# Two activation buffers, new engine orders, and stores issued by GpSimd in an RWKV-plus-MoE kernel

### Which function is being tuned?

```python
xx = concat([zeros, x[:, :-1]], 1) - x
xxx = x + xx * maa_x
lora = tanh(xxx @ maa_w1).reshape(B, T, 5, 32)
mw, mk, mv, mr, mg = einsum('btfd,fdc->fbtc', lora, maa_w2)
xw = x + xx * (maa_w + mw)          # and so xk, xv, xr, xg
r, k, v = xr @ Wr, xk @ Wk, xv @ Wv
g = tanh(xg @ gate_w1) @ gate_w2
wdec = exp(-exp(time_decay + tanh(xw @ decay_w1) @ decay_w2))
y = wkv6(r, k, v, wdec, u)          # S = w*S + k v ; y = r (S + u k v)
yn = groupnorm(y) * ln_g + ln_b
x = layernorm(x + (yn * g) @ Wo)
# experts
xn = x / rms(x) * norm_weight
logits = xn @ router_weight.T + router_bias
probs = softmax(logits)
_, idx = top_k(logits.T, capacity)  # each expert takes 512 tokens
...
x = layernorm(x + moe(x))
```

### Which lines change?

`xT` gets two buffers, so the load for sequence n waits for the last reader of n-2. The stores of the table rows and logits go from SyncE to GpSimd, as a piece after the four tail pieces of the round. The orders of TensorE, ScalarE and VectorE are new. The buffer `ysq` becomes a view of `yn`, and the waits for the two are changed to fit.

```diff
 TURNS = {
-    "pe": "FBFBFFBFFBTFTBFTFBTFFBFFBFBBTBTBTLTLF",
-    "act": "TFFFTBTBBFFBFFBTTTTTFTFFLTLF",
-    "dve": "FBFFFBBFFBTTBTBTBFTFBBTBTBTFFBTBFPPFTLTFL",
-    "pool": "TTTT",
-    "sp": "ISXK",
+    "pe": "FBFBBFFFBTFTFBTFFBFTBFFBFBBBTLTBTLFTF",
+    "act": "TFTFBTFBBFFBFBFTTTTTLTFFLFTF",
+    "dve": "FBBFBFFTTFFBBTTBBTFTBFBBTBTBFTBPPFFFFLLTT",
+    "pool": "TTTTS",
+    "sp": "IXK",
 }
...
-        xT = sb("xT", [P, HP, T + 1])
+        xT = sb("xT", [P, 2, HP, T + 1])
...
-        ysq = sb("ysq", [P, 2, CH * HP, N])
+        ysq = yn[:, :, :].rearrange("p c (q g i) -> p (c q g i)", q=2, i=N).rearrange("p (q g i) -> p q g i", q=2, i=N)
...
             def load_xT(n):
-                me.need("dve", "front", "xv", n - 1)
-                sp.dma_start(xT[:, :, 1:T + 1], xT_dram[:, :, n * T:n * T + T]).then_inc(xT_in, 16)
+                me.need("dve", "front", "xv", n - 2)
+                sp.dma_start(xT[:, n % 2, :, 1:T + 1], xT_dram[:, :, n * T:n * T + T]).then_inc(xT_in, 16)
...
-            rounds(TURNS["sp"], K=stack, I=xT_ahead, X=load_xtok, S=store)
-            sp.wait_ge(table_out, 16 * NB)
-            sp.wait_ge(logits_out, 16 * CH * NB)
+            rounds(TURNS["sp"], K=stack, I=xT_ahead, X=load_xtok)
...
-            rounds(TURNS["pool"], T=tail)
+            def store(n):
+                me.need("act", "tail", "xn3", n)
+                me.need("dve", "tail", "probs", n)
+                pool.dma_start(io["table"][n * T:n * T + T, :].rearrange("(c p) d -> p c d", p=P), table[:, :, :])\
+                    .then_inc(table_out, 16)
+                me.need("act", "tail", "lg", n)
+                for c in range(CH):
+                    pool.dma_start(io["logitsT"][:, n * T + c * P:n * T + c * P + P], lt[c * 32:c * 32 + E, :])\
+                        .then_inc(logits_out, 16)
+                yield
+
+            rounds(TURNS["pool"], T=tail, S=store)
+            pool.wait_ge(table_out, 16 * NB)
+            pool.wait_ge(logits_out, 16 * CH * NB)
...
             def tail(n):
-                me.need("dve", "tail", "ssq1", n - 1)
+                me.need("pe", "tail", "zt1", n - 1)
...
-                me.need("pe", "tail", "zt1", n - 1)
+                me.need("dve", "tail", "ssq1", n)
```

More of the change, by code:

```diff
@@ L88 @@
 TURNS = {
-    "pe": "FBFBFFBFFBTFTBFTFBTFFBFFBFBBTBTBTLTLF",
-    "act": "TFFFTBTBBFFBFFBTTTTTFTFFLTLF",
-    "dve": "FBFFFBBFFBTTBTBTBFTFBBTBTBTFFBTBFPPFTLTFL",
-    "pool": "TTTT",
-    "sp": "ISXK",
+    "pe": "FBFBBFFFBTFTFBTFFBFTBFFBFBBBTLTBTLFTF",
+    "act": "TFTFBTFBBFFBFBFTTTTTLTFFLFTF",
+    "dve": "FBBFBFFTTFFBBTTBBTFTBFBBTBTBFBTPPFFFFLLTT",
+    "pool": "TTTTS",
+    "sp": "IXK",
 }
@@ L760, in _ @@
             v = nc.vector
-            v.memset(xT[:, :, 0:1], 0.0).then_inc(zeros_ready, 1)
+            v.memset(xT[:, :, :, 0:1], 0.0).then_inc(zeros_ready, 1)
             v.memset(zero[:, :], 0.0).then_inc(zeros_ready, 1)
@@ L791, in pre @@
                 me.need("dve", "front", "m_v1", n - 1)
-                me.did(v.tensor_tensor(xx[:, :, :], xT[:, :, 0:T], xT[:, :, 1:T + 1], ALU.subtract), "pre", "xx")
+                me.did(v.tensor_tensor(xx[:, :, :], xT[:, n % 2, :, 0:T], xT[:, n % 2, :, 1:T + 1], ALU.subtract), "pre", "xx")
                 yield
@@ L797, in pre @@
                     me.did(v.scalar_tensor_tensor(xxx[:, hp, :], xx[:, hp, :], col(MAA["x"], hp),
-                                                  xT[:, hp, 1:T + 1], ALU.mult, ALU.add), "pre", f"xxx{hp}")
+                                                  xT[:, n % 2, hp, 1:T + 1], ALU.mult, ALU.add), "pre", f"xxx{hp}")
                 yield
@@ L825, in front @@
                     me.need("dve", "front", f"m_{f}1", n)
-                    me.did(v.tensor_tensor(mix[f][:, :, :], mix[f][:, :, :], xT[:, :, 1:T + 1], ALU.add), "front",
+                    me.did(v.tensor_tensor(mix[f][:, :, :], mix[f][:, :, :], xT[:, n % 2, :, 1:T + 1], ALU.add), "front",
                            f"x{f}")
```

### What did one profiled run look like?

One profiled execution on the slowest core, in us unless ns is written; L12 is line 12 of the kernel. 1 busy time (PEld: TensorE's weight loads), 2 busy tenths in 40 slices (PEclk: granted clock), 3 DMA queues, 4 the chain that ended last, 5 costly groups with the idle time before them and its releaser, 6 DMA issues. The chain is left out here.

```text
span 1548.2 us, 40257 instructions
## 1 busy us (share of the span) xinstructions
PE 1170.9 (76%) x17494; PEld 868.7 (56%) x17494; DVE 1043.4 (67%) x2274; ACT 721.2 (47%) x1218; POOL 409.6 (26%) x367
## 2 busy tenths in 40 slices
PE   4798789789789878978987863120999999999800
PEld 1355566456456556645645652120898888888800
DVE  5648767667767767876776642776676766767468
ACT  1244354345336426434543532440656657566326
POOL 4001001001001100100110111203567667677322
PEclk8989999899899989999999965555999999999955
DMA  4111221220221221122022001703356556465385
GB/s 99 43 32 36 63 58 30 58 63 25 58 72 31 47 68 50 38 58 68 20 58 72 18 15 44 290 0 108 86 136 174 150 133 179 121 167 161 40 261 187
DMA packets 96034, 132.22 MB, mean 85 GB/s; under 512 B 12913, under 2 KB 75505, under 8 KB 95345
## 3 DMA queue, kind: packets, MB, share of 16 engines
q1 hardware_dynamic: 72432, 91.09, 20.0%
q0 software_dynamic: 14912, 30.16, 8.4%
q10 hardware_dynamic: 8512, 8.39, 1.6%
HBM read 77.43 MB, written 35.39 MB: 73 GB/s over the span
## 5 line engine op out<-in xcount | busy, mean ns | idle before, releaser
L607 POOL TENSOR_TENSOR yrs<-yvar,neghalf 128x8 f32<-128x8 f32 x32 | 57.3, 1808 | 552.9 <-DVE yvar L900 552.9
L822 DVE SCALAR_TENSOR_TENSOR mix<-FB,cols,xx 128x512 f32<-128x512 f32 x160 | 112.6, 746 | 94.3 <-PE FB L352 94.3
L303 PEld LDWEIGHTS LV<-R,K 64*32 64x32 f32 x9728 | 110.3, 115 | 82.0 <-issue 49.5
L1560 PE MATMUL YB<-w2h,hh 128*128 128x256 f32 x512 | 144.1, 281 | 0.0
L1560 PE MATMUL YB<-w2l,hh 128*128 128x256 f32 x512 | 142.8, 279 | 0.0
L1560 PE MATMUL YB<-w2h,hl 128*128 128x256 f32 x512 | 142.8, 279 | 0.0
L352 PE MATMUL FB<-loras,w2s 128*128 128x512 f32 x160 | 73.5, 546 | 91.2 <-DMA loras<-lora_l 76.0
L303 PE MATMUL LV<-R,K 64*32 64x32 f32 x9728 | 124.0, 211 | 24.3 <-issue 15.5
L1341 POOL DMA_INDIRECT tmp_acc<-yg,tokadd x64 | 111.9, 1749 | 41.9 <-DVE yg L1467 23.6
L1449 DVE TENSOR_TENSOR hl<-hid,hh 128x512 fp32r<-128x512 f32 x128 | 86.2, 694 | 47.9 <-ACT hh L1397 47.8
L645 ACT ACTIVATE dg<-FB 128x512 f32<-128x512 f32 x16 | 9.6, 598 | 206.6 <-PE FB L373 206.6
(11 more groups left out here) (242 smaller groups left out, 2837.1 us busy)
## 6 DMA issues: line engine op xcount, KB each, us to landing
fw<-in_fc1T SPq DMA_DIRECT2D x16, 1024.0 KB, 8.5
fw<-in_fc2T SPq DMA_DIRECT2D x16, 1024.0 KB, 10.5
tmp_table<-table SPq DMA_DIRECT2D x16, 544.0 KB, 3.2
tmp_acc<-zeros POOLq DMA_DIRECT2D x4, 2080.0 KB, 17.5
xT<-in_xT SPq DMA_DIRECT2D x16, 512.0 KB, 3.9
loras<-lora_h SPq DMA_DIRECT2D x128, 64.0 KB, 2.4
loras<-lora_l SPq DMA_DIRECT2D x128, 64.0 KB, 2.0
xtok<-in_x SPq DMA_DIRECT2D x16, 512.0 KB, 4.7
```

Of the source, the lines that this page charges most:

```text
L303: ins = mm(LV[s0:s0 + w, par, o:o + w], k[i, hp, t0 + s0:t0 + s0 + w], r[i, hp, t0 + tt:t0 + tt + w], start=True, stop=True, tile_position ...
L607: me.did(g.tensor_tensor(yrs[:, j, :], yvar[:, j, :], neghalf[:, :], ALU.pow), "tail", f"yr{j}")
L822: me.did(v.scalar_tensor_tensor(mix[f][:, hp, :], bank[:, :], col(MAA[f], hp), xx[:, hp, :], ALU.add, ALU.mult), "front", f"m_{f}{hp}")
L1560: ins = mm(YB[j // 2][:, half:half + C], h_[:, f, slots], w[:, f, :], start=(f == 0 and i == 0 and j % 2 == 0), stop=(f == FT - 1 and i == 2),
```

### How fast was the old version?

| | before |
|---|---|
| time, median of 3 runs | 1539.56 us (1538.17 to 1556.99) |
| the profiled execution | 1550.0 us, its span 1548.2 us |
| TensorE busy over the span | 1170.9 us (76%) |
| VectorE busy | 1043.4 us (67%) |
| ScalarE busy | 721.2 us (47%) |
| GpSimd busy | 409.6 us (26%) |
| from 115 to 850 us: TensorE, VectorE, ScalarE, GpSimd busy | 625.29, 533.93, 338.27, 73.27 us of 735 |
| from 115 to 850 us: granted TensorE clock | 0.93 |

### Did it help?

The changed kernel takes 1586.18 us (median of 4 runs, 1571.17 to 1598.14) against 1538.98 us before. The changed kernel is slower by 2.7%.

A forecast was written before the change was run, and what follows sets the result against it. The prediction took TensorE as nearly always busy in the attention round: 20.7 - 17 - 1.9 = 1.8 us gained per round, less than 1 if gaps add up, some 15 rounds, 15 to 27 us; 1518 us, range 1485 to 1548.

The forecast's parts named there:

- The step that failed: Attention round: 20.7 us to the first transpose of yn would shrink; the rest, about 34 us of TensorE work, would stay.
- The wait for the LoRA rows: Start of each attention round: TensorE's wait for stacked LoRA rows, 72.7 us in 15 waits over 750 us, would mostly go.
- The new gaps: TensorE at two consecutive levels and before k0: new gaps could cut the 1.8 us gain per round to less than 1.
- The end of the stage: End of the attention stage: the GpSimd stores may cost a few us more.
- The way to be slower: Group norm's rsqrt late behind five GpSimd stores: 4 us a round over 15 rounds, about 1600 us; slower by over 2%: 0.12.

### Why was the prediction wrong?

The forecast was 1518 us, faster by 15 to 27 us, with a range of 1485 to 1548 us; 1586 us were measured (1580 in the runs compared here) against 1539 us before, so some 41 us were lost.

**The main cause.** The new engine orders bring a second stretch per round (the 55 us or so in which the attention stage moves on by one sequence) in which TensorE runs at 0.50 of its clock, 1.2 GHz and not 2.4. The time that the lower clock took away in the part of a round behind its first 25 us rose from 0.5 to 3.0 us; the round grew by 2.3 us, from 55.0 to 57.3, while TensorE's idle time hardly changed (7.8 and 7.4 us). With the GpSimd stores and both buffers kept but the three old orders put back, the kernel took 1510.5 us, so the orders cost 70 us. With only the late part of the orders new, from the reads of the recurrent state on, it took 1595.5 us: 85 us more than with the old orders, and in all 14 rounds the clock fell there, with 4.7 us lost a round against 0.2 us with the old orders. In the changed kernel it fell in 10 of 14 rounds. With four dense products of 3.70 us in all added at the place from which the dense v projection had been moved away, it fell in 4 of 14 rounds, the loss was 1.0 us, and of the 59 us of added work only 37 showed in the time. What sets off the fall is not settled: the missing dense products are one candidate, new short waits ahead of it (1.5 us in each round with only the late part new) another.

The Trainium skill's page "TensorE: Matmul & The Clock Gate" (Part 1, What's actually happening) says that the array's clock is gated by how busy TensorE has been recently. The two levels are those of this trace; but in the round from 515 to 574 us TensorE was busy for 4.8 of the 6 us ahead of the fall (551 to 557 us) and for all of the 10 us of low clock behind it, so the busy share of a profile does not by itself tell that the clock will hold.

**The step that failed.** The prediction split a round in two: 20.7 us from the first mix product to the first transpose of `yn` (the output of the group norm), and the 34 us behind that, which it took as "TensorE work that stays", with a length read off where the clock was mostly full. That length belonged to the old order. On the mean of 13 rounds the second part took 33.8 us before and 37.8 us after. Of the 4 us more, 1.9 are a k projection that the new order moved there, as the prediction had reckoned; the other 2.1 us are the same products run slower: the time lost to the clock in this part rose from 0.3 to 2.6 us, while TensorE was idle for 1.2 us in both. The clock term was not in the sum at all; at the start of the round it was visible in the trace before, as a dense product pair of 1.22 us where the same pair took 0.72 us elsewhere.

**The wait for the LoRA rows** was expected mostly to go. It went wholly, from 72.7 us over 750 us to no row at all. With the old orders kept, the rest of the change did most of that (28.0 us left) and was worth 30 us of the time; SyncE's queue before, where the stores are what comes last ahead of the copies of these rows, points to the stores and not to the second `xT` buffer.

**The new gaps** were expected to eat up most of that gain: 1.8 us a round left, or less than 1. On the mean of 13 rounds nothing was left: the first part of the round went from 21.4 to 19.6 us, and the k projection of 1.9 us that moved behind it makes that 21.5. The reason given was right in part: two recurrence levels in a row wait for VectorE's K, 46.0 us in 26 waits over 750 us. Two terms were not foreseen. The gaps of TensorE for which the profile shows no cause grew from 7.6 to 24.7 us over the same stretch. And the half-clock stretch at the start of a round cost 4.1 us (the time lost to the clock in its first 25 us), against 3.4 us before; with only the early part of the orders new it cost 5.4 us, against 2.6 us with the old orders, and the kernel took 1559.5 us.

**The end of the stage** was expected to cost a few us. It cost 7.6 us: from the last probabilities to the reload of the logits it took 12.3 us with GpSimd stores and 4.6 us with them back on SyncE. The Trainium skill's page "DMA: Bandwidth & Descriptors" (SWDGE vs HWDGE vs iDMA) says that GpSimd computes its descriptors in software and that the hardware path of SyncE is set up faster. The trace has the longer time, 12.3 against 4.6 us, but the issues themselves are shorter on GpSimd (1.95 us for four against 2.42 us), and it does not show which part of the rest is the computing of descriptors.

**The way to be slower** that the prediction named, GpSimd reaching the group norm's rsqrt late, is not what happened in the rounds: VectorE's wait for that result, 7.9 us before, has no row after. But with the stores back on SyncE the changed kernel took 1554.5 us, 26 us less, of which the end of the stage explains 7.6. So GpSimd stores do slow the rounds under the new orders; through what is open. The gaps of TensorE without a cause shown were 13.5 us with the stores back, against 24.7.

### What carries over to other kernels?

A new order is not a permutation of fixed durations: before the rest of a round is taken as unchanged, look at the granted clock by windows in it, and at which dense products stand between the narrow ones. Here TensorE's busy time rose at an equal count of records (1170.9 to 1221.2 us for 17494), and what lay behind it was a lower clock and no wait. When one change has several parts, the good one can hide: with the old orders the rest of the change was worth 2.2%, and the new orders that were put in with it took that and 41 us more.

### What was not expected of the hardware?

TensorE's granted clock fell to 0.50 in the midst of work, behind a gap of 1.5 us, and stayed there for 9 us while the records show the engine busy throughout (504 to 513 us with the late part new, 34 records). Adding 59 us of dense work at the place from which dense work had gone, with all the new orders in, cost 37 us. The last stores of rows and logits were through, so that the reload could start, 4.6 us after the last probabilities from SyncE's queue and 12.3 us after them from GpSimd's, though the issues of the logits took less time on GpSimd (1.95 us for four, 2.42 us on SyncE).
